# The last tile's group norm and channel mix, cut into two halves by batch row

**Trace summary.** The page is one execution under the profiler, slowest core; times in us unless marked ns, Lnnn a source line. Parts: engine busy times, 40 slices in busy tenths (PEclk is TensorE's granted clock), DMA queues, the critical chain, the costliest instruction groups (busy, mean ns, idle before and its releaser), DMA issues.

```text
span 1005.8 us, 14530 instructions
## 1 busy us (share of the span) xinstructions
PE 916.9 (91%) x5552; PEld 645.9 (64%) x5552; DVE 668.9 (66%) x1143; ACT 309.6 (31%) x494; POOL 302.0 (30%) x196
## 2 busy tenths in 40 slices
PE   3987799999999999999999999999999999989567
PEld 2674387755867578755867578755867578646434
DVE  3337864788458974789478974788458974778340
ACT  2033214342143314332143314332154314232201
POOL 0425311452025431352025431352025431351000
PEclk9697799999999999999999999999999999999769
DMA  9300000000000003300011110000000000000000
GB/s 343 127 1 0 1 2 1 0 1 0 0 0 0 0 3 103 107 1 2 1 42 43 43 43 1 0 1 21 0 0 0 0 23 1 1 0 22 1 0 22
DMA packets 4930, 24.03 MB, mean 24 GB/s; under 512 B 592, under 2 KB 1232, under 8 KB 2704
## 3 DMA queue, kind: packets, MB, share of 16 engines
q1 hardware_dynamic: 4880, 23.34, 6.3%
HBM read 21.24 MB, written 2.10 MB: 23 GB/s over the span
## 4 chain that ended last, share of the span: by engine, by line
PE 60%; DVE 26%; issue 12%; ACT 1%; DVEq 1%; POOL 0%; DMA 0%; POOLq 0%; SPq 0%; ACTq 0%
PE PT L511 17%; DVE QB L988 5%; PE PO L520 5%; PE PM L520 5%; DVE RD L997 5%; PE EX L642 4%; PE PO L511 4%; PE EX L632 4%; PE PO L657 4%; PE PM L511 3%; DVE KB L970 3%; PE EX L583 2%; PE PT L611 2%; DVE MX L930 2%; PE PM L569 2%
## 5 line engine op out<-in xcount | busy, mean ns | idle before, releaser
L286 POOL TENSOR_TENSOR PR<-RB,KB 128x512 f32<-128x512 f32 x80 | 99.1, 1249 | 127.8 <-DVE WT L972 55.6
L254 POOL TENSOR_TENSOR MX<-MX,XA 128x1024 f32<-128x1024 f32 x32 | 69.4, 2181 | 205.9 <-DVE MX L943 168.5
L632 PE MATMUL EX<-PR,CONST 128*128 128x512 f32 x160 | 87.3, 648 | 15.1 <-DVE QB L988 7.8
L988 DVE TENSOR_TENSOR QB<-EX,VB 128x512 f32<-128x512 f32 x112 | 77.0, 687 | 27.1 <-PE EX L632 23.7
L280 POOL TENSOR_TENSOR PR<-RB,KB 128x512 f32<-128x512 f32 x16 | 37.7, 2379 | 124.9 <-DVE SQ L896 90.8
L1068 DVE TENSOR_TENSOR ST<-EX,CONST 128x512 f32<-128x512 f32 x64 | 41.9, 686 | 48.9 <-PE EX L642 48.7
L997 DVE TENSOR_REDUCE RD<-QB 128x64 f32<-128x512 f32 (+2 forms) x104 | 71.4, 686 | 3.6
L313 POOL TENSOR_TENSOR X<-X,MX 128x1024 f32 (+1 forms) x8 | 18.9, 2361 | 173.8 <-DVE MX L1011 173.8
L511 PE MATMUL PT<-MX,Wk 128*128 128x256 f32 x256 | 64.6, 398 | 0.0
L511 PE MATMUL PO<-MX,Wfk 128*128 128x256 f32 x256 | 60.5, 392 | 4.2 <-DVE MX L910 4.2
L520 PE MATMUL PO<-Wo,XM 128*128 128x512 f32 x128 | 59.3, 618 | 4.0 <-DVE XM L1112 4.0
(11 more groups left out here) (135 smaller groups left out, 1786.5 us busy)
## 6 DMA issues: line engine op xcount, KB each, us to landing
Wk<-squares SPq DMA_DIRECT2D x2, 1024.0 KB, 7.2
Wv<-squares SPq DMA_DIRECT2D x2, 1024.0 KB, 9.0
Wr<-squares SPq DMA_DIRECT2D x2, 1024.0 KB, 8.1
Wg<-squares SPq DMA_DIRECT2D x2, 1024.0 KB, 9.1
Wo<-squares SPq DMA_DIRECT2D x2, 1024.0 KB, 11.5
Wfk<-squares SPq DMA_DIRECT2D x2, 1024.0 KB, 12.4
Wfr<-squares SPq DMA_DIRECT2D x2, 1024.0 KB, 13.3
Wfv<-squares SPq DMA_DIRECT2D x2, 1024.0 KB, 14.3
```

The lines of the kernel that those rows point to most:

```text
L254: nc.gpsimd.tensor_tensor(mx[:, :, :, :], mx[:, :, :, :], XA[:, :, :, 1:T + 1], ALU.add).then_inc(s["mixed"], 1)
L286: nc.gpsimd.tensor_tensor(o[:, :].rearrange("p (k t s) -> p k t s", t=h, s=h), r.unsqueeze(3).broadcast_to(shape), k.unsqueeze(2).broadcas ...
L632: last = nc.tensor.matmul(EX[c % 2][:, :], HEAD, PR[BUFFER[c]][:, :], start=True, stop=True)
L988: nc.vector.tensor_tensor(out[:, :].rearrange("p (k t s) -> p k t s", t=h, s=h), EX[c % 2][:, :].rearrange("p (k t s) -> p k t s", t=h, s= ...
```

**Old kernel.**

| what | us |
|---|---|
| median of three runs (lowest, highest) | 1007.24 (1006.53, 1008.81) |
| the profiled execution's own time | 1007.63 |
| its span in the trace | 1005.8 |
| recurrence of the last tile summed in PO (end of L736) | 943.6 |
| last tile: first matmul with Wo starts, last ends | 956.26, 965.7 |
| last tile: transposes for the channel mix (L539) start, end | 969.80, 971.8 |
| last tile: first matmul with Wfk starts, last ends | 975.92, 985.6 |
| last tile: Wfr ends, Wfv ends | 992.5, 999.5 |
| last tile: DMA of the result issued | 1002.77 |

**Task.**

```python
xa = ln(x, ln1_w, ln1_b)                      # five mixes, projections r, k, v, g, decay w
for l in range(L):                            # the recurrence, 32 heads of 16 x 16
    out = r_l @ (u * a + s);  s = a + w_l * s # a = outer(k_l, v_l)
y = group_norm(out over heads of 16) * gn_w + gn_b
x = x + (y * g) @ Wo.T
xc = ln(x, ln2_w, ln2_b)
sxc = shifted(xc) - xc
xk2, xr2 = xc + sxc * fmaa_k, xc + sxc * fmaa_r
rr = sigmoid(xr2 @ fWr.T)
kk = square(relu(xk2 @ fWk.T))
x = x + rr * (kk @ fWv.T)
```

**Modification.** For the last tile of the last layer each engine now runs a function of its own, `last_tile`, from the group norm on. It goes through each step twice, for batch row 0 and batch row 1, with 512 columns each. The transposed results go to other banks of PSUM (EX and PT). VectorE instead of GpSimd adds the gated channel mix to X, and the tile is stored by two DMAs. The other tiles stay as they were.

```diff
+        def c_channels(b, g):
+            return (PT_BANKS, EX)[b][g // 2][:, g % 2 * T:(g % 2 + 1) * T]
+
+        def heads_of(t, b):
+            return t.rearrange("p (g b h) -> p g b h", g=G, b=B)[:, :, b, :]
...
@@ sync @@
-            for tau in range(NT):
+            for tau in range(NT - 1):
 
                 sp.wait_ge(s["tiles_done"], (NL - 1) * NT + tau + 2)
                 sp.dma_start(out[:, tau * XT:(tau + 1) * XT], X[:, tau * XT:(tau + 1) * XT]).then_inc(s["out_stored"], 16)
-            sp.wait_ge(s["out_stored"], 16 * NT)
+            for b in range(B):
+
+                sp.wait_ge(s["tiles_done"], NL * NT + b + 1)
+                rows = slice((NT - 1) * XT + b * E, (NT - 1) * XT + (b + 1) * E)
+                sp.dma_start(out[:, rows], X[:, rows]).then_inc(s["out_stored"], 16)
+            sp.wait_ge(s["out_stored"], 16 * (NT - 1 + B))
@@ gpsimd @@
-                if ln is not None:
-                    for f in (F_V, F_R, F_G):
-                        add_mix(m, f)
+                if ln is None:
+                    return
+                for f in (F_V, F_R, F_G):
+                    add_mix(m, f)
@@ scalar @@
+            def last_tile(n, l):
+
+                for b in range(B):
+                    act.wait_ge(s["gcentred"], n + 1 + b)
+                    nc.scalar.activation(SQ[:, :, b, :], XM[:, :, b, :], ACT.Square).then_inc(s["gsquared"], 1)
+                for b in range(B):
+                    act.wait_ge(s["gvar_ready"], n + 1 + b)
+                    nc.scalar.activation(heads_of(GSTD, b), heads_of(GSTD, b), ACT.Sqrt, bias=EPS, scale=1.0 / HS).then_inc(s["gstd"], 1)
+                for b in range(B):
+                    act.wait_ge(s["gback"], n + 1 + b)
+                    for g in range(G):
+                        last = nc.scalar.activation(XM[:, g, b, :], EX[b][:, g * T:(g + 1) * T], ACT.Identity,
+                                                    scale=VEC[:, l, V_GNW, g:g + 1], bias=VEC[:, l, V_GNB, g:g + 1])
+                    last.then_inc(s["gweighted"], 1)
+                for b in range(B):
+                    deviations(n + 3 + b, b, b + 1)
+                for b in range(B):
+                    act.wait_ge(s["turned_c"], n + 1 + b)
+                    for g in range(G // 2):
+                        last = nc.scalar.activation(XC[:, g, b, 1:T + 1], c_channels(b, g), ACT.Identity,
+                                                    scale=VEC[:, l, V_LN2W, g:g + 1], bias=VEC[:, l, V_LN2B, g:g + 1])
+                    last.then_inc(s["weighted_low"], 1)
+                for b in range(B):
+                    hidden = KT.rearrange("p (g b) t -> p g b t", b=B)[:, :, b, :]
+                    act.wait_ge(s["fk_ready"], n + 1 + b)
+                    nc.scalar.activation(hidden, PM_BANKS[b].rearrange("p (g t) -> p g t", t=T), ACT.Relu).then_inc(s["fk_relu"], 1)
+                    act.wait_ge(s["fk_relu"], n + 1 + b)
+                    nc.scalar.activation(hidden, hidden, ACT.Square).then_inc(s["fk_squared"], 1)
+                for b in range(B):
+                    act.wait_ge(s["fr_ready"], n * B + b + 1)
+                    nc.scalar.activation(FGATE[:, b * E:(b + 1) * E], PO[:, b * E:(b + 1) * E], ACT.Sigmoid).then_inc(s["fr_gate"], 1)
@@ tensor @@
+            def last_tile(n, l):
+
+                pe.wait_ge(s["kv_masked"], (n + 1) * NTURN)
+                for b in range(B):
+                    pe.wait_ge(s["gnormed"], n + 1 + b)
+                    for g in range(G):
+                        last = nc.tensor.transpose(EX[b][:, g * T:(g + 1) * T], XM[:, g, b, :], IDENT)
+                    last.then_inc(s["gback"], 1)
+                pe.wait_ge(s["gcentred"], n + B)
+                for b in range(B):
+                    pe.wait_ge(s["gated"], n + 1 + b)
+                    by_rows(PO, XM, W["Wo"], s["wo_ready"], (b,))
+                pe.wait_ge(s["gweighted"], n + B)
+                for b in range(B):
+                    pe.wait_ge(s["normed_c"], n + 1 + b)
+                    for g in range(G):
+                        last = nc.tensor.transpose(c_channels(b, g), flat(SQ)[:, b * E + g * P:b * E + (g + 1) * P], IDENT)
+                    last.then_inc(s["turned_c"], 1)
+                for b in range(B):
+                    pe.wait_ge(s["fk_in"], n + 1 + b)
+                    for go in range(G):
+                        for gi in range(G):
+                            last = nc.tensor.matmul(PM_BANKS[b][:, go * T:(go + 1) * T], W["Wfk"][:, gi, go * P:(go + 1) * P],
+                                                    MX[0][:, gi, b, :], start=(gi == 0), stop=(gi == G - 1))
+                    last.then_inc(s["fk_ready"], 1)
+                for b in range(B):
+                    pe.wait_ge(s["fr_in"], n + 1 + b)
+                    by_rows(PO, MX[1], W["Wfr"], s["fr_ready"], (b,))
+                    pe.wait_ge(s["fk_squared"], n + 1 + b)
+                    for g in range(G):
+                        last = nc.tensor.matmul(EX[b][:, :], KT[:, g * B + b, :], W["Wfv"][:, g, :], start=(g == 0), stop=(g == G - 1))
+                    last.then_inc(s["fv_ready"], 1)
@@ vector @@
+            def last_tile(n, l, tau):
+
+                wkv = PO[:, :].rearrange("p (g b h j) -> p g b h j", g=G, b=B, j=HS)
+                shape = [P, G, P // HS, HS]
+                by_head = [XM[:, :, b, :].rearrange("p g (h j) -> p g h j", j=HS) for b in range(B)]
+                for b in range(B):
+                    mean = heads_of(GMEAN, b)
+                    chain(nc.vector.tensor_reduce(out=mean, in_=wkv[:, :, b, :, :], axis=AX.X, op=ALU.add))
+                    chain(nc.vector.tensor_scalar(mean, mean, 1.0 / HS, None, ALU.mult))
+                    nc.vector.tensor_tensor(by_head[b], wkv[:, :, b, :, :], mean.unsqueeze(3).broadcast_to(shape), ALU.subtract).then_inc(s["gcentred"], 1)
+                for b in range(B):
+                    dve.wait_ge(s["gsquared"], n + 1 + b)
+                    squares = SQ[:, :, b, :].rearrange("p g (h j) -> p g h j", j=HS)
+                    nc.vector.tensor_reduce(out=heads_of(GSTD, b), in_=squares, axis=AX.X, op=ALU.add).then_inc(s["gvar_ready"], 1)
+                step(nc.vector.tensor_copy(XC[:, :, :, 0], CARRYC[:, :, :]))
+                for b in range(B):
+                    dve.wait_ge(s["gstd"], n + 1 + b)
+                    chain(nc.vector.reciprocal(heads_of(GSTD, b), heads_of(GSTD, b)))
+                    dve.wait_ge(s["gcentred"], n + 1 + b)
+                    nc.vector.tensor_tensor(by_head[b], by_head[b], heads_of(GSTD, b).unsqueeze(3).broadcast_to(shape), ALU.mult).then_inc(s["gnormed"], 1)
+                for b in range(B):
+                    gates = GT[:, :].rearrange("p (g b t) -> p g b t", g=G, b=B)[:, :, b, :]
+                    dve.wait_ge(s["gweighted"], n + 1 + b)
+                    nc.vector.tensor_tensor(XM[:, :, b, :], XM[:, :, b, :], gates, ALU.mult).then_inc(s["gated"], 1)
+                x = [X[:, tau * XT + b * E:tau * XT + (b + 1) * E] for b in range(B)]
+                for b in range(B):
+                    dve.wait_ge(s["wo_ready"], n * B + b + 1)
+                    chain(nc.vector.tensor_tensor(x[b], x[b], PO[:, b * E:(b + 1) * E], ALU.add))
+                    chain(nc.vector.bn_stats(STATS[:, b, :], x[b]))
+                    nc.vector.bn_aggr(MEANVAR[:, b, :], STATS[:, b, :]).then_inc(s["stats_ready"], 1)
+                    inverse(n + 3 + b, b, b + 1)
+                    nc.vector.tensor_scalar(flat(SQ)[:, b * E:(b + 1) * E], x[b], MEANVAR[:, b, 0:1], RSTD[:, b:b + 1],
+                                            ALU.subtract, ALU.mult).then_inc(s["normed_c"], 1)
+                for b in range(B):
+                    dve.wait_ge(s["turned_c"], n + 1 + b)
+                    for g in range(G // 2, G):
+                        last = nc.vector.tensor_scalar(XC[:, g, b, 1:T + 1], c_channels(b, g),
+                                                       VEC[:, l, V_LN2W, g:g + 1], VEC[:, l, V_LN2B, g:g + 1], ALU.mult, ALU.add)
+                        step(last)
+                    dve.wait_ge(s["weighted_low"], b + 1)
+                    settle()
+                    chain(nc.vector.tensor_tensor(SX[:, :, b, :], XC[:, :, b, 0:T], XC[:, :, b, 1:T + 1], ALU.subtract))
+                    for v, dst, done_sem in ((V_FK, MX[0], s["fk_in"]), (V_FR, MX[1], s["fr_in"])):
+                        for g in range(G):
+                            last = nc.vector.scalar_tensor_tensor(out=dst[:, g, b, :], in0=SX[:, g, b, :], scalar=VEC[:, l, v, g:g + 1],
+                                                                  in1=XC[:, g, b, 1:T + 1], op0=ALU.mult, op1=ALU.add)
+                            if g < G - 1:
+                                step(last)
+                        last.then_inc(done_sem, 1)
+                for b in range(B):
+                    half = FGATE[:, b * E:(b + 1) * E]
```

(12 more changed lines are left out.)

**After the run.** Faster: a run takes 0.98% less time than it did.

The changed kernel takes 997.45 us (median of four runs, 995.51 to 1000.25) against 1007.37 us of the kernel before, run beside it (1006.53 to 1008.81). The ratio is 0.9902, with a 95% interval of 0.9873 to 0.9932. The profiled execution took 998.8 us; its span is 997.0 us.

A forecast was written before the change was run, and what follows sets the result against it. The end was taken as set by the last tile's own chain, whole tiles passed between engines while TensorE waits most of 32 us. Gains of 7.2 + 1.65 + 0.6 = 9.5 us; predicted 997.7 us, range 995.0 to 1001.0.

The forecast's parts named there:

- Group norm in halves lets Wo start 3 us earlier: Last tile's group norm: first gated half at 953.3, Wo starts 3 us earlier and ends near 962.5 instead of 965.7.
- The layer norm of the first half hides behind the second half's Wo, and Wfk starts on one half: Between Wo and Wfk: Wfk starts once one half is mixed, near 967.7 instead of 975.92, 8.2 us won.
- Wfk gets dearer: Wfk: 64 passes at 0.128 us, 8.2 us, plus 2.5 for low clock; 10.7 instead of 9.9, ending 7.2 us earlier.
- Wfr and Wfv keep their time: Matmuls behind Wfk in the last tile: Wfr and Wfv keep their 13.8 us at full clock.
- The end: After the gate: VectorE add of 0.69 replaces GpSimd's 2.34 us, 1.65 less; half-size last store estimated 0.6 us less.
- TensorE's clock falls in the waits as before: Last tile: half clock for Wo's first 4.7 us of matmuls and about 5 us of Wfk, adding 2.5 there.
- The feared case: TensorE stays at half clock to the end: Wfk 16.4, Wfr with Wfv 27.6 us, near 1017 us; slower given 0.02.

The follow-up runs named there:

- filled changed kernel: The changed kernel with unread 512-column matmuls (6, 1, 2 and 1) put into TensorE's waits of the last tile; 993.59 us, ratio to the kernel before 0.9859.
- filled kernel before: The kernel before with unread matmuls (7, 3, 4 and 4) put into TensorE's waits of the last tile; 1003.0 us, ratio to the unfilled kernel before 0.996.

**Why the prediction was right.**

The forecast was 997.7 us with a range of 995.0 to 1001.0; 997.45 was measured. The main cause of the gain is overlap inside the last tile. With nothing else left to run, half of the tile is normalised, turned and mixed while TensorE works on the other half, and Wfk starts as soon as one half is mixed. Counted from VectorE's first step behind the recurrence, the matmuls with Wfr are reached 7.2 us earlier, a shorter end adds 2.3, and the program ends 9.5 us earlier. TensorE's clock is not the main cause: with matmuls whose results nothing reads put into TensorE's waits, the clock stayed at full in both kernels, and the tail of the changed one was still 7.8 us shorter.

- **Group norm in halves lets Wo start 3 us earlier.** Right in kind, too large in size: 2.4 us. Two halves on VectorE cost 0.69 us each where the whole cost 1.22, and four 128-column ScalarE steps per half (2.90 us for all eight) are dearer than four of 256 (1.93 us). But Wo then ran 8.83 instead of 9.45 us, because the clock returned to full 3.5 us into it, where the forecast kept the 4.7 us of the kernel before, so it ended 3.0 us earlier where 3.2 was forecast. With the group norm part alone put back to whole tiles the kernel took 1000.39 us, and Wfk started 3.0 us later, though only 1.6 of that was left at the end of the profiled execution.
- **The layer norm of the first half hides behind the second half's Wo, and Wfk starts on one half: 8.2 us won at its start.** Right in kind, 7.7 in size. With Wfk alone put back to one piece it started 3.7 us later, Wfr started 3.5 us later, and the kernel took 1001.95 us. The other 1.0 us of the 4.7 won between Wo and Wfk was not undone by itself. It is a balance of three, read from that kernel and the kernel before: the second half's turn (transposes on TensorE) starts 2.9 us after Wo instead of 4.1, because the first half's layer norm is hidden; it takes 0.66 instead of 1.97 us, being four transposes at full clock instead of eight at half; and the steps behind it, in smaller pieces, take 5.6 instead of 4.2 us.
- **Wfk gets dearer, 10.7 instead of 9.9 us, and ends 7.2 us earlier.** The 7.2 came out by luck. From its first pass to the first of Wfr it took 10.2 us, against 9.7 before (9.9 is the length of the whole group of passes in the timeline, which overlaps Wfr; the forecast's 7.2 goes by 9.7, as 9.9 would have given 7.4). Inside the 10.7 two sizes were off. A narrow pass was priced at 0.128 us, again from the length of a group, 2.05 us for 16; with the clock at full the 64 passes took 7.33 us up to the first pass of Wfr, 0.115 each, and not 8.2. The half clock lasted 6.2 us into Wfk instead of 5 and cost 2.9 us (10.2 - 7.33) instead of 2.5. So Wfk was forecast half a microsecond too dear and its start half a microsecond too early (8.2 against 7.7 us won), and the two cancel.
- **Wfr and Wfv keep their time.** Right: 14.0 us from the first Wfr pass to the last gate in both.
- **The end: 1.65 us by the add on VectorE and 0.6 us by the smaller last store.** Right. The add took 0.69 us instead of 2.34, and from issuing the last store to the end of the span passed 2.45 us instead of 3.03. With the end alone put back (GpSimd adds, one store of 512 KB) the kernel took 1000.23 us and its tail was 2.3 us longer. The Trainium skill, "DMA: Bandwidth & Descriptors", section "Anatomy of one DMA", written for DMAs that GpSimd issues, gives a fixed cost near 2.0 us and 436 bytes per nanosecond. By it 256 KB less would save 0.60 us (an estimate from that page); the traces' 0.58 for a store issued by SyncE agrees.
- **TensorE's clock falls in the waits as before.** Right: it fell ahead of Wo and again ahead of Wfk, in both kernels. The feared case, half clock to the end near 1017 us, did not come: in all five traces of kernels without unread matmuls 2.4 GHz came back inside Wfk and stayed through Wfv. The Trainium skill, "TensorE: Matmul & The Clock Gate", section "What's actually happening", says that the throttled state is the default and that activity lifts it; the traces agree, as unread matmuls in its waits kept the mean clock of the changed kernel's tail at 1.00 against 0.83. In the gain the clock is a small part: the work at half clock is 2.4 us shorter (14.1 to 11.7), worth about 1.2 us by estimate, and 1.7 us of the tail's 9.5 went away when the clock was held in both kernels.

One thing is not settled: the share of each part. Putting back the group norm part costs 2.9 us by the medians, Wfk 4.5 and the end 2.8, while the profiled tails give 1.6, 3.4 and 2.3. The changed kernel was not run again beside them; set against the kernel before as run beside each (1006.32 us there, 1007.37 with the changed kernel) the three cost 4.0, 5.5 and 3.8 us. The runs of the changed kernel lie 4.7 us apart, and the 95% intervals of the group norm's and the end's ratios (0.9929 to 0.9962, 0.9921 to 0.9954) overlap that of the changed kernel (0.9873 to 0.9932). Only one execution of each was profiled, and these differ in how long the half clock lasts inside Wfk (6.2 us in the changed kernel, 3.3 with the whole group norm). So the early start of Wfk is the largest of the three by every measure, and which of the other two is larger stays open.

**What to carry to other kernels.**

At the end of a program, where no next tile fills the waits, a chain that hands whole tiles from engine to engine can be cut in two, even where the pieces cost more: here VectorE's step went from 1.22 to 2 x 0.69 us and Wfk, at full clock, from 7.0 to 7.3 us, and Wfr still started 7.2 us earlier. Look at what the tail waits for at each hand-over: starting a matmul group on half of its input (3.5 us) was worth more than the faster add and the smaller last store together (2.3 us). Add and store on the engine that is already there when the last piece arrives: an extra hand-over to GpSimd and a whole store instead of half a one cost 2.3 us.

The changed kernel leaves a wait. Its first half is turned at 963.83 us, but Wfk begins at 968.91, because VectorE and ScalarE take the second half's layer norm (from 963.43 on) ahead of the first half's mixing. Whether the other order pays was not tested.

**What the runs showed of the hardware.**

- The spell at half clock inside Wfk has no fixed length. The same 64 passes took 10.2 us in the changed kernel, with 2.4 GHz back after 6.2 us, and 8.8 us with the whole group norm ahead of them, with 2.4 GHz back after 3.3. With only the end put back, where everything up to the gates is as in the changed kernel, it was 6.2 and 10.2 us again. The Trainium skill, "TensorE: Matmul & The Clock Gate", section "What's actually happening", says that the number of slow matmuls at the start of a burst also varies from run to run; no run here shows it, as one execution of each kernel was profiled.
- Matmuls that nothing reads, put into the waits, held the clock at 1.00 through the whole tail and shortened it by 5.1 us in the changed kernel and 6.8 us in the kernel before, although they come ahead of the real matmuls on TensorE. By the medians it is 3.9 us in the changed kernel (993.59 against 997.45) and 4.8 in the kernel before (1003.0 against 1007.78).
- Transposes through TensorE follow the clock as matmuls do: the eight float32 transposes for the channel mix took 1.97 us at half clock in the kernel before and 1.09 us with the clock held.
- A float32 pass of 128 columns with its own weight load kept a pace of 0.115 us at full clock (7.33 us for the 64 of the filled changed kernel), and a 256-column one 0.219 (7.01 us for the 32 of the filled kernel before): the narrow passes cost 5% more for the same columns.
